# Row-tiled lift, separate banks for the last mixing, and a re-ordered attention and router tail

**Profile.** One profiled execution on the slowest core, in us unless ns is written; L12 is line 12 of the kernel. 1 busy time (PEld: TensorE's weight loads), 2 busy tenths in 40 slices (PEclk: granted clock), 3 DMA queues, 4 the chain that ended last, 5 costly groups with the idle time before them and its releaser, 6 DMA issues.

```text
span 937.4 us, 24129 instructions
## 1 busy us (share of the span) xinstructions
PE 695.2 (74%) x10916; PEld 422.7 (45%) x10916; DVE 578.7 (62%) x760; ACT 311.5 (33%) x444; POOL 90.1 (10%) x111
## 2 busy tenths in 40 slices
PE   4859995666689965765799879979887894079910
PEld 2446663111545631114465456537435683058810
DVE  1266886898478868984688679946315658014512
ACT  0103545930134559501254597002132130014300
POOL 2000000000000000000000000000010002743375
PEclk7577997689789996796899979999886787589955
DMA  8200001001300000003100000030033000236311
GB/s 299 70 25 7 11 8 68 1 1 68 123 17 3 1 2 1 2 23 116 69 2 2 2 2 3 3 136 8 23 73 155 1 2 6 58 91 168 87 24 43
DMA packets 38656, 42.21 MB, mean 45 GB/s; under 512 B 26733, under 2 KB 32666, under 8 KB 37786
## 3 DMA queue, kind: packets, MB, share of 16 engines
q1 hardware_dynamic: 35066, 32.28, 11.0%
q0 software_dynamic: 3488, 8.39, 3.1%
HBM read 32.26 MB, written 8.39 MB: 43 GB/s over the span
## 4 chain that ended last, share of the span: by engine, by line
PE 67%; DVE 16%; POOL 6%; issue 5%; DMA 2%; ACT 1%; SPq 1%; POOLq 0%; DVEq 0%; ACTq 0%
PE banks L1261 12%; PE banks L1154 7%; PE banks L1242 7%; PE banks L1169 7%; DVE pool L654 5%; PE banks L1251 4%; PE banks L1230 4%; POOL slots_x L469 3%; PE banks L1138 3%; POOL big L484 3%; PE banks L1407 3%; PE banks L1523 3%; DVE pool L643 3%; PE banks L1326 2%; PE banks L1195 2%
## 5 line engine op out<-in xcount | busy, mean ns | idle before, releaser
L513 ACT ACTIVATE big<-banks,cur 128x512 f32<-128x512 f32 x192 | 121.6, 684 | 172.1 <-PE banks L1261 172.1
L710 DVE BATCH_NORM_STATS2 pool<-big 128x6 f32<-128x512 f32 x192 | 120.7, 678 | 61.7 <-ACT big L513 61.5
L1261 PEld LDWEIGHTS banks<-tyx,pool 64*128 64x128 f32 x1536 | 97.2, 194 | 84.8 <-issue 78.0
L643 DVE STREAM_TRANSPOSE pool<-big 128x1024 f32<-128x1024 f32 x96 | 111.8, 1221 | 15.4 <-PE banks L1154 7.7
L1261 PE MATMUL banks<-tyx,pool 64*128 64x128 f32 x1536 | 116.1, 293 | 4.0 <-DVE pool L704 4.0
L1154 PE MATMUL banks<-pool,fyw 32*32 32x512 f32 x1536 | 70.7, 760 | 57.7 <-DVE pool L654 43.3
L499 ACT ACTIVATE big<-big,bn 128x1024 f32<-128x1024 f32 x96 | 109.0, 1226 | 2.2 <-DVEq L742 2.2
L704 DVE STREAM_TRANSPOSE pool<-banks 128x2048 f32<-128x2048 f32 x24 | 88.7, 3711 | 4.0 <-PE banks L1230 4.0
L1407 PE MATMUL banks<-ident 128*128 128x256 bf16 x352 | 54.0, 316 | 32.8 <-DMA slots_x<-big,slot 32.1
L1169 PE MATMUL banks<-pool,fxs 64*64 64x384 f32 x384 | 67.9, 830 | 9.2 <-DVEq L658 5.1
L1242 PE MATMUL banks<-big,cur 64*64 64x512 f32 x512 | 72.2, 635 | 2.6 <-DVE pool L704 2.6
(11 more groups left out here) (234 smaller groups left out, 800.1 us busy)
## 6 DMA issues: line engine op xcount, KB each, us to landing
pool<-in_L_tok_fw SPq DMA_DIRECT2D x24, 768.0 KB, 5.5
pool<-in_w_first SPq DMA_DIRECT2D x4, 1024.0 KB, 9.1
slots_x<-big POOLq DMA_DIRECT2D x2, 1536.0 KB, 8.1
pool<-slots_x SPq DMA_DIRECT2D x24, 128.0 KB, 2.6
slots_y<-big POOLq DMA_DIRECT2D x24, 128.0 KB, 2.6
pool<-in_w_two SPq DMA_DIRECT2D x32, 32.5 KB, 2.1
pool<-in_x SPq DMA_DIRECT2D x64, 8.0 KB
pool<-in_L_ffn_W SPq DMA_DIRECT2D x32, 32.0 KB, 2.1
```

The source lines that it names most:

```text
L513: act.activation(dst, P[c % 2].rearrange("p (h n) -> p h n", h=2), ACT.Identity, bias=cur[:, 128:129]).then_inc(free, 1)
L643: dve.transpose(vt[:, (2 * j + i // 2) % 3, o:o + 1024], big[:, j, i * 1024:(i + 1) * 1024]).then_inc(vt_ready, 1)
L710: dve.bn_stats(stats[:, (2 * p + a) * NC + c, :], src).then_inc(stat_done, 1)
L1261: last = pe.matmul(o, zt[m, p % 2, c * 4 + k, :], tyx[m, :], start=False, stop=(k == 3))
```

**Old kernel.**

| what | value |
|---|---|
| median of 3 runs | 939.17 us (938.02 to 942.38) |
| the profiled execution's own time | 939.15 us |
| its span in the trace | 937.4 us |
| PE, DVE, ACT, POOL busy | 695.2, 578.7, 311.5, 90.1 us |
| granted TensorE clock, 22 to 39 us (the lift) | 0.50 of full speed |
| granted TensorE clock, 639 to 662 us (last mixing) | 0.99 |
| granted TensorE clock, 662 to 676 us | 0.77 |
| granted TensorE clock, 711 to 730 us (key, value, query matmuls) | 0.50 |
| granted TensorE clock, 743 to 755, 755 to 771, 771 to 780 us | 0.81, 0.82, 0.82 |

**Task.**

```python
h = jnp.concatenate([x, gx, gy], axis=-1)
v = h @ p_w + p_b                                   # the lift to 32 channels
for i in range(L):                                  # L = 4
    x1 = _fourier_layer(v, W1, W2)                  # rfft2, mode products, irfft2
    x2 = jnp.einsum('bcxy,cd->bdxy', v, w_w[i]) + w_b[i][None, :, None, None]
    v = x1 + x2
    v = (v - mean) * jax.lax.rsqrt(var + BN_EPS)    # over images and pixels
    v = v * bn_g[i][None, :, None, None] + bn_b[i][None, :, None, None]
    if i < L - 1:
        v = jax.nn.relu(v)
h = einsum(v, q_w) + q_b
# attention on the layer norm of h
qkv = jnp.einsum('bnc,oc->bno', x, W_qkv) + b_qkv
k = _layernorm(k, kln_w, kln_b); v = _layernorm(v, vln_w, vln_b)   # groups of 4, std with ddof=1
kv = jnp.einsum('bhnd,bhne->bhde', k, v) / HW
out = jnp.einsum('bhnd,bhde->bhne', q, kv)
ret = out + bias
return jax.nn.gelu(jnp.einsum('bnc,oc->bno', ret, W_proj) + b_proj, approximate=False) + bias
# feed-forward on the layer norm of h + attention
logits = xf @ Wr + br
topk_logits, topk_idx = jax.lax.top_k(logits, TOP_K)   # TOP_K = 2 of 64
```

**Change tried.**

- The lift: the selection matrix and the transformed spectra are copied to four groups of 32 rows, and the matmuls of two successive steps k use one group each. ScalarE no longer waits for all constants at its start, two of the four first weight loads are issued behind the constants, and VectorE builds the selection matrix after its first copies.
- The last mixing: the channel product is made once per step, in two banks of its own (`plain`), and the mode products in other banks, double-buffered. ScalarE copies out twice the channel product. VectorE adds it to the mode products and sums the product of that with the mode products, in place of the statistics. The sums of the low-frequency part over `minus_p` and `spec` fall away, and four of the six remaining parts (`turned_part`) are issued after the pixel projection.
- Attention: ScalarE squares from PSUM, the weight of the key and value norms is applied as they leave PSUM, `deviation(2, ...)` stands before the copies of the queries, TensorE waits for each quarter of `kvm`, and `keep_busy(16)` falls away; the first `keep_busy(48)` is now 84.
- Router: the un-normalised tokens `res` are turned, and multiplied with a centred router matrix; VectorE scales the logits with the reciprocal deviation and adds the bias. `keep_busy(60)` falls away. ScalarE makes the normalised tokens from then on, in 16 instructions.

```diff
-            sp.dma_start(liftr, lift_w[0:1, :].broadcast_to([24, CH])).then_inc(first_in, 16)
+            sp.dma_start(liftr, lift_w[0:1, :].broadcast_to([128, CH])).then_inc(first_in, 16)
...
-            for i in range(4):
+            for i in range(2):
...
+            for i in range(2, 4):
+                load_weights(0, i)
...
-            act.wait_ge(consts_in, NCONST)
...
+            def twice_out(k):
+
+                act.wait_ge(x_full, k + 1)
+                if k > 1:
+                    act.wait_ge(v_taken, k)
+                act.activation(twice[min(k, 1)].rearrange("p (h n) -> p h n", h=2),
+                               banks[:, 0:1024].rearrange("p (h n) -> p h n", h=2)[:, :, 0:384], ACT.Copy,
+                               scale=2.0).then_inc(x_copied, 1)
+
             def mixed_out(k):
 
                 y = vlow[k].rearrange("p (b n) -> p b n", n=32)
+                act.wait_ge(v_taken, k + 1)
                 for v in range(2):
-                    o = (k % 3) * 1024 + v * 512
-                    act.wait_ge(v_taken, 2 * k + v + 1)
+                    o = 1024 + (k % 2) * 1024 + v * 512
                     act.activation(y[:, :, v * 12:v * 12 + 12], banks[:, o:o + 384].rearrange("p (x b) -> p b x", b=B),
                                    ACT.Copy).then_inc(v_copied, 1)
...
-                act.wait_ge(kv_taken, b + 1)
-                act.activation(sq[:, b * 512:(b + 1) * 512], xc[:, b * 512:(b + 1) * 512], ACT.Square).then_inc(sq_ready, 1)
+                act.wait_ge(kv_full, b + 1)
+                act.activation(sq[:, b * 512:(b + 1) * 512], (PA + PB)[b][:, :], ACT.Square).then_inc(sq_ready, 1)
+            deviation(2, 1.0 / 3, 512)
             for b in range(4):
                 act.wait_ge(q_full, b + 1)
                 act.activation(qt[:, b * 512:(b + 1) * 512], (PC + PD)[b][0:64, :], ACT.Copy).then_inc(qt_ready, 1)
-            deviation(2, 1.0 / 3, 512)
...
             act.preload_act_table(ACT.Sqrt)
+            xt_out(1)
             deviation(3, 1.0, TT)
-            xt_out(1)
-            for b in range(2):
-                act.wait_ge(lg_full, b + 1)
-                act.activation(lg[:, b * 512:(b + 1) * 512], PA[b][:, :], ACT.Copy).then_inc(lg_ready, 1)
+            act.wait_ge(rstd_ready, 1)
+            for t in range(TT):
+                act.activation(xn[:, t * 64:(t + 1) * 64], xc[:, t * 64:(t + 1) * 64], ACT.Copy,
+                               scale=red3[:, t:t + 1]).then_inc(xn2_ready, 1)
...
+            dve.wait_ge(first_in, NFIRST)
+            dve.tensor_reduce(delta, ident[:, :].rearrange("p (g m) -> p m g", g=QG), mybir.AxisListType.X, ALU.add).then_inc(lsel_ready, 1)
+            dve.wait_ge(lsel_ready, 1)
+            dve.tensor_tensor(lsel.rearrange("p (m c) -> p m c", m=24), liftr.unsqueeze(1).to_broadcast([128, 24, CH]),
+                              delta[:, 0:24].unsqueeze(2).to_broadcast([128, 24, CH]), ALU.mult).then_inc(lsel_ready, 1)
...
+            def columns_of(base):
+                return banks[:, base:base + 1024].rearrange("p (h n) -> p h n", h=2)[:, :, 0:384]
+
+            halves = pool_[:, 768:1536].rearrange("p (h n) -> p h n", h=2)
+            y0 = vlow[0][0:64].rearrange("p (b n) -> p n b", n=32)[:, 0:KX, :]
+
+            def taken(k):
 
                 dve.wait_ge(v_full, k + 1)
-                for v in range(2):
-                    o = (k % 3) * 1024 + v * 512
...
+                dve.wait_ge(x_copied, k + 1)
+                twice_, mixed_ = twice[min(k, 1)].rearrange("p (h n) -> p h n", h=2), columns_of(1024 + (k % 2) * 1024)
+                then(dve.tensor_tensor(halves, mixed_, twice_, ALU.add))
+                if k == 0:
...
+                dve.scalar_tensor_tensor(halves, halves, 1.0, mixed_, ALU.mult, ALU.mult,
+                                         accum_out=cross[:, k:k + 1]).then_inc(v_taken, 1)
+                dve.wait_ge(v_taken, k + 1)
...
+            def weighted(b):
+
+                w_ = lnwb[:, 0:128].unsqueeze(1).to_broadcast([128, 4, 128])
+                dve.tensor_tensor(grouped(xc[:, b * 512:(b + 1) * 512], 128), grouped((PA + PB)[b][:, :], 128), w_,
+                                  ALU.mult).then_inc(kv_taken, 1)
             for b in range(4):
-                dve.wait_ge(kv_full, b + 1)
-                dve.tensor_copy(xc[:, b * 512:(b + 1) * 512], (PA + PB)[b][:, :]).then_inc(kv_taken, 1)
-            for b in range(4):
 
                 dve.wait_ge(sq_ready, b + 1)
+                if b > 0:
+                    weighted(b - 1)
                 step(dve.tensor_reduce(red2[:, b * 128:(b + 1) * 128], grouped(sq[:, b * 512:(b + 1) * 512], 4),
                                        mybir.AxisListType.X, ALU.add))
             dve.sem_inc(var_ready, 1)
+            weighted(3)
+            dve.wait_ge(kv_taken, 4)
             dve.wait_ge(std_ready, 2)
-            step(dve.tensor_scalar(red3[:, 0:512], red3[:, 0:512], EPS, None, ALU.add))
             kv3 = kv.rearrange("p (t n) -> p t n", t=TT)
             for h in range(2):
 
                 s_, r = slice(h * 1024, (h + 1) * 1024), red3[:, h * 256:(h + 1) * 256]
+                step(dve.tensor_scalar(r, r, EPS, None, ALU.add))
                 step(dve.reciprocal(r, r))
                 step(dve.tensor_tensor(grouped(kv[:, s_], 4), grouped(xc[:, s_], 4), spread(r, 4), ALU.mult))
...
+                b_ = lnwb[:, 128:256].unsqueeze(1).to_broadcast([128, TT // 2, 128])
+                half = kv3[:, h * TT // 2:(h + 1) * TT // 2]
+                step(dve.tensor_tensor(half, half, b_, ALU.add))
                 dve.sem_inc(kv_ready, 1)
...
             for b in range(4):
...
             step(dve.tensor_tensor(res, res, xn, ALU.add))
-            dve.wait_ge(gelu_ready, 2)
-            step(dve.tensor_tensor(res, res, gl, ALU.add))
-            normalise(res, xn, 3)
-            dve.sem_inc(xn_ready, 1)
-
             for b in range(2):
-                dve.wait_ge(lg_ready, b + 1)
+                dve.wait_ge(gelu_ready, b + 1)
+                s_ = slice(b * 512, (b + 1) * 512)
+                dve.tensor_tensor(res[:, s_], res[:, s_], gl[:, s_], ALU.add).then_inc(res_ready, 1)
+            dve.wait_ge(res_ready, 2)
+            moments(res, 3)
+            dve.sem_inc(rstd_ready, 1)
+            dve.wait_ge(br_in, 16)
+
+            for b in range(2):
+                dve.wait_ge(lg_full, b + 1)
+                s_ = slice(b * 512, (b + 1) * 512)
+                step(dve.tensor_tensor(grouped(lg[:, s_], 64), grouped(PA[b][:, :], 64), spread(red3[:, b * 8:b * 8 + 8], 64),
+                                       ALU.mult))
+                step(dve.tensor_tensor(grouped(lg[:, s_], 64), grouped(lg[:, s_], 64),
+                                       brb.unsqueeze(1).to_broadcast([128, 8, 64]), ALU.add))
...
+                    r = slice((k % 2 * 2 + h) * 32, (k % 2 * 2 + h + 1) * 32)
+                    mm = pe.matmul(P[h][:, 0:384], lsel[r, k * 128:(k + 1) * 128], xsp[r, h * 384:(h + 1) * 384], start=True,
...
             def plain(k):
 
-                if k == 0:
-                    pe.wait_ge(cur_ready, LAYERS)
-                    pe.wait_ge(c_free, C0 + (LAYERS - 2) * CL + CI + JN + 2)
-                if k > 2:
-                    pe.wait_ge(v_copied, 2 * k - 4)
+                if k > 0:
+                    pe.wait_ge(x_copied, k)
                 for v in range(2):
-                    o = (k % 3) * 1024 + v * 512
-                    pe.matmul(banks[:, o:o + 384], cur[:, 0:128], spec[:, k, v * 12:v * 12 + 12, :], start=True,
-                              stop=True).then_inc(x_full, 1)
+                    last = pe.matmul(banks[:, v * 512:v * 512 + 384], cur[:, 0:128], spec[:, k, v * 12:v * 12 + 12, :], start=True,
+                                     stop=True)
+                last.then_inc(x_full, 1)
 
             def mixed(k):
 
-                pe.wait_ge(x_taken, 2 * k + 2)
-                for v in range(2):
-                    o = (k % 3) * 1024 + v * 512
-                    pe.matmul(banks[:, o:o + 384], cur[:, 0:128], spec[:, k, v * 12:v * 12 + 12, :], start=True, stop=False)
+                if k > 1:
+                    pe.wait_ge(v_copied, 2 * k - 2)
                 pe.wait_ge(w_ready, (LAYERS - 1) * STEPS + k + 1)
                 w = wlast[k].rearrange("p (x n) -> p x n", x=KX)
                 for t in range(2):
                     if t == 1:
+                        plain(k)
                         pe.wait_ge(m_turn, k + 1)
                     for x_ in range(12):
                         for h in range(2):
                             r, v = slice(h * 64, (h + 1) * 64), (t + h) % 2
-                            o, kx = (k % 3) * 1024 + v * 512 + x_ * 32, v * 12 + x_
-                            last = pe.matmul(banks[r, o:o + 32], w[r, kx, :], spec[r, k, kx, :], start=False, stop=(x_ == 11))
+                            o, kx = 1024 + (k % 2) * 1024 + v * 512 + x_ * 32, v * 12 + x_
```

(105 more changed lines are left out.)

88 lines of the change are left out of this document (38 added, 50 removed).

**Estimate beforehand.** TensorE was taken to set the end in every stage touched. Lift 7.5, last mixing with low-frequency part 14.5, and attention with router 17 sum to 39 us, giving 900 us; 2 us of new waits make 902, range 889 to 917 us.

**After the run.** Run time went down by 2.5%.

The kernel after takes 915.64 us (median of 4 runs, 911.98 to 918.19) against 938.68 us for the kernel before (938.02 to 942.38). The ratio is 0.9748, with a 95% interval of 0.9705 to 0.9792: 23 us saved, where I had forecast 37. The forecast range (889 to 917 us) holds the time, at its edge. The profiled execution took 918.19 us, with a span of 916.4 us, so it is the longest of the four. Two of the six executions of the variant with 48 dummies took 954 and 957 us, against 911 to 921 us for its other four, and are left out of its ratio.

A forecast was written before the change was run, and what follows sets the result against it.

The forecast's parts named there:

- The lift: First stage: twelve matmuls one after another, 15.71 us, become about 7 to 8 us set by VectorE's additions; 7.5 us saved.
- The last mixing: Last mixing stage: the second copy of the channel product disappears, 9.1 us of matmuls, with TensorE still keeping the pace.
- The low-frequency part: After the last mixing: 5.7 us of minus_p sums vanish, 2.8 us move behind the projection, 3.1 us given back.
- Attention and router: Stages after the pixels' sum: query matmuls, VectorE passes, dummies and router savings, together 17 us.
- The query matmuls: Attention: 7.03 us of query matmuls leave the path, replaced by about 1 us of squares and sums.
- the two VectorE passes: Attention: two VectorE passes less save 2.5 us.
- The 3.3 us for 16 dummy matmuls left out: Attention: the dropped dummy matmuls save 3.3 us.
- The router: From gelu to logits: 15.7 us, 9.21 of them dummies, become about 9 us, with 1.3 us more on VectorE; 5.5 us saved.
- The 84 dummies: Attention: a higher clock after 84 dummies may add some saving; no size given.
- The rival, a clock at 0.50 from the last mixing on: Fewer matmuls and dummies keep the clock at 0.50, end near 945 us; chance of slower by over 0.5% 0.02.

**Why the prediction was right in direction and 14 us too bold.**

The kernel became 23 us faster (938.68 to 915.64 us) because of three savings that add up. Each part alone, on the kernel before, gave 6.7 us (lift in row groups), 6.3 us (last mixing and low-frequency part) and 7.0 us (attention and router), each known to within 3 or 4 us; together 20.0 us, against 23.0 for the whole change, which the intervals allow. The 14 us missing from the forecast of 37 were lost in two places: the last mixing, and the attention and router tail. That the stated range (889 to 917 us) still holds the time is owed to its width: one term of the sum, the 9.1 us of the mixing, came to nothing.

1. **The lift: right.** I had forecast 7.5 us from running four matmuls of 32 rows at once. The trace shows 8.2 us, 0.6 of them from an earlier start. The first four run together in 1.66 us, where one alone took 1.31 us before; the later eight wait for banks, and four take 2.51 us, because VectorE's additions of 0.97 us share the pace. The stage took 9.0 us instead of 16.7, not the 7 to 8 I had counted. The Trainium skill, page "TensorEngine Tiling (Array Packing)", section Theoretical Speedup, gives up to four times for 32 rows; by the trace it is 4 x 1.31 / 1.66 = 3.2 times for the first four, and 1.9 for the stage, because of the additions. With this part alone the kernel took 931.08 us instead of 937.77.

2. **The last mixing: the step that failed.** I had written that ScalarE and VectorE have about 2 us of work per step of 4.6 us, so that TensorE keeps the pace, and counted 9.1 us of removed matmuls as time. The stage took 37.1 us instead of 37.0. The matmuls themselves did become shorter by what I had counted: at full clock and without a stop the new stage comes to an estimated 27.8 us (29.4 us with VectorE's block cut in two, less 1.6 us of low clock). I had left out the 5.5 us block of line sums on VectorE. The kernel before had 5.6 us of them too (646.05 to 651.67 us), but its steps went round three pairs of banks; the new ones alternate between two, and a bank is only free when VectorE has read it and ScalarE has copied it.
3. **The low-frequency part: right mechanism, smaller.** I had counted 5.4 us for dropping the sums over `minus_p` and moving four parts behind the projection, net of a later end (5.7 + 2.8 - 3.1; the text gave 2.5 us for the end and the sum took 3.1). From the last mode product to the sum of the pixels it took 36.4 us instead of 40.9: 4.5 us. The low-frequency part does now end last, at 694.54 us.

4. **Attention and router: 17 forecast, 13.6 by the two profiles, 7 by the times.** The query matmuls left the path and the two VectorE passes fell away as forecast. The 3.3 us for 16 dummy matmuls left out were an error of sign, by one profile each: in the four kernels without them TensorE pauses before the attention product, the clock falls to 0.50, and the attention and projection matmuls take 9.9 to 14.1 us. With the 16 put back they took 7.8 us, and the stage from the last key-value product to the last gelu took 10.2 us instead of 13.4. The router gave 4.6 us (24.3 to 19.7 from the last gelu to the expert counts) where I had said 5.5. The 84 dummies before the tokens are turned ended 2.5 us after the tokens were ready, and cost just that (with 48 the stage from the pixels' sum to the first key-value product took 24.8 us instead of 27.3). Lastly, the profile of before flatters this part: there TensorE rested 4 us before the tokens were turned and ran the key, value and query matmuls at 0.50; two other kernels with the old tail took 26.2 and 32.5 us for the stage that took 36.2 in that profile. I had read a fall of the clock that comes in some runs as the stage's price. From the pixels' sum to the first indirect write the three traces with the old attention and router take 81.0 to 88.4 us and the five with the new one 70.7 to 77.2 us. Why the times of the part alone give only 7 us (3 to 10 by the interval) stays open.

5. **The rival, a clock at 0.50 from the last mixing on: wrong in extent, right in kind.** I had warned that with fewer matmuls and dummies the clock might stay at 0.50 through to the end, for 945 us. It fell for 13 us in the mixing and for some 9 us in the attention, and took about 6 and 4 us there, not the 43 us that lie between 945 and 902.

What stays open: the layers 0 to 2, with the same instructions in all kernels, took 497.8 us before and 504.0 after in the profiles. The three kernels with the old lift took 496.6 to 505.3 us and the five with the new one 499.3 to 505.3 us in this stage, so no effect of the lift is shown and none is excluded. Such differences between equal instructions may be why the parts' gains are only known to within 3 or 4 us.

**What to carry to other kernels.**

When matmuls are taken out of a stage that TensorE bounds, list everything the reading engines do between two of its steps, odd blocks too, and check it against the number of banks: the block that was hidden behind three pairs is not hidden behind two. A stop of 1.2 us cost 6 us more through the clock, and cutting one 5.5 us block on another engine in two won both back in the trace. Dummy matmuls should be neither added nor dropped by count: look at whether TensorE waits there, what clock the matmuls behind get, and compare more than one profile before a low clock is counted as a stage's price.

**What the runs showed of the hardware that I had not expected.**

- The granted clock fell right behind a stop of 1.0 to 1.24 us, in four of four kernels, in the middle of a stage that was otherwise busy; it came back after some 7 us in one of them and after some 13 us in the others.
- A pause of that length isn't always followed by a fall. Before its first matmul the new mixing has a pause of 1.61 or 1.62 us in all five kernels that have it; the clock fell to 0.50 some 2 us behind it in three of them (the kernel after, the one with the block cut and the one with 48 dummies). In the other two it had been at 0.50 during the pause and rose to 1.00 with the first matmuls. Around the pause of 1.46 us before the turning of the tokens, with 48 dummies, it stayed at 1.00 throughout.
- The same instructions (layers 0 to 2) took between 496.6 and 505.3 us from kernel to kernel, a spread of 1.7%, with the granted clock differing in single stretches (0.83 in 200 to 250 us of the kernel before, 0.75 in the matching stretch, 192 to 242 us, of the kernel after). The kernel before by itself ran from 931.74 to 942.68 us in 21 runs.
- 16 dummy matmuls took 3.28 us at a mean clock of 0.54 (743.3 to 746.6 us) in the kernel before and 1.92 us at 1.00 where they were put back in the kernel after: the price of a dummy is itself set by the clock that it is to hold. In the kernel before they came after a pause of 2.75 us in the key-value products and did not hold it.
